# Moving the one-column instructions of a tile loop from GpSimd to VectorE

## The edit

`shared_weight` goes from GpSimd's list to VectorE's, one tile behind the logits, with a wait on `rtotal` and one multiplication in place of two. `extras` of tiles 5 to 7, which GpSimd had, are VectorE's as those of tiles 0 to 4 were. GpSimd keeps `mark_absent`, `scale_h` and `weigh_high`.

```diff
--- before.py
+++ after.py
@@ -25,7 +25,6 @@
 FIRST, HEAD = D + 2, 3 * D + 2
 
 AHEAD = 3
-LATE = 5
 PITCH = N + 16
 
 
@@ -141,7 +140,6 @@
         prob_ready = sem("prob_ready")
         empty_ready = sem("empty_ready")
         extra_ready = sem("extra_ready")
-        late_extra_ready = sem("late_extra_ready")
         total_ready = sem("total_ready")
         rtotal_ready = sem("rtotal_ready")
         weight_ready = sem("weight_ready")
@@ -351,27 +349,13 @@
                     pool.tensor_scalar(g_hi[:, t, :], hs[:, t, :], prob[:, t, H:H + 1], 1.0, ALU.mult, ALU.mult)\
                         .then_inc(g_hi_ready, 1)
 
-                def shared_weight(t):
-
-                    pool.tensor_scalar(weight[:, t:t + 1], prob[:, t, H:H + 1], rtotal[:, t:t + 1], 1.0, ALU.mult, ALU.mult)\
-                        .then_inc(weight_ready, 1)
-
-                def extras(t):
-                    c = slice(t, t + 1)
-                    pool.wait_ge(c_absent_ready, t + 1)
-                    pool.tensor_scalar(extra[:, c], c_absent[:, c], H / ABSENT, deg[:, c], ALU.mult, ALU.add)\
-                        .then_inc(late_extra_ready, 1)
-
                 for t in range(AHEAD):
                     mark_absent(t)
                 for t in range(NT):
-                    if t + 1 >= LATE and t + 1 < NT:
-                        extras(t + 1)
                     scale_h(t)
                     if t + AHEAD < NT:
                         mark_absent(t + AHEAD)
                     weigh_high(t)
-                    shared_weight(t)
                 add_gates()
                 subtract_gates()
                 round_gates()
@@ -637,13 +621,19 @@
                 def totals(t):
                     c = slice(t, t + 1)
                     dve.wait_ge(prob_ready, t + 1)
-                    dve.wait_ge(*((extra_ready, t + 1) if t < LATE else (late_extra_ready, t - LATE + 1)))
+                    dve.wait_ge(extra_ready, t + 1)
                     dve.tensor_scalar(total[:, c], prob[:, t, H:H + 1], extra[:, c], psum_[:, c], ALU.mult, ALU.add)\
                        .then_inc(total_ready, 1)
 
                 def invert(t):
                     dve.wait_ge(total_ready, t + 1)
                     dve.reciprocal(rtotal[:, t:t + 1], total[:, t:t + 1]).then_inc(rtotal_ready, 1)
+
+                def shared_weight(t):
+
+                    dve.wait_ge(rtotal_ready, t + 1)
+                    dve.tensor_scalar(weight[:, t:t + 1], prob[:, t, H:H + 1], rtotal[:, t:t + 1], None, ALU.mult)\
+                       .then_inc(weight_ready, 1)
 
                 def weigh_low(t):
 
@@ -671,8 +661,10 @@
                         invert(t - 1)
                     if t + 1 < NT:
                         own_column(t + 1)
-                    if t + 1 < LATE:
+                    if t + 1 < NT:
                         extras(t + 1)
+                    if one:
+                        shared_weight(t - 1)
                     if two:
                         weigh_low(t - 2)
```

## The computation

```python
h = x @ others_weight
e = u1[:, idx1] + u2[:, idx2]          # logits by pairs of nodes
e = jnp.where(e >= 0, e, ALPHA * e)
att = jnp.where(adj > 0, e, NEG_BIG)
att = jax.nn.softmax(att, axis=1)
out = jnp.einsum('bik,bkl->bil', att, h) + x @ self_weight
...
x = _layernorm(x + out)
# then 5 steps of:
m = adj @ h                            # both message matrices are adj
z = sigmoid([m, m] @ w3.T + h @ u3.T + b); r = sigmoid([m, m] @ w4.T + h @ u3.T + b)
h = (1 - z) * h + z * tanh([m, m] @ w5.T + (r * h) @ u5.T + b)
```

## Where the time went without the edit

| | before |
|---|---|
| median of 3 runs | 120.24 us (119.56 to 121.22) |
| profiled execution, its own time | 119.13 us |
| its span, slowest core | 117.3 us (all cores 116.3 to 117.3) |
| granted TensorE clock of the cores | 0.985 to 0.996 |
| PE busy (TensorE matmul) | 108.8 us, 93% of the span |
| DVE busy (VectorE) | 69.8 us, 59% |
| ACT busy (ScalarE) | 66.1 us, 56% |
| POOL busy (GpSimd) | 53.8 us, 46% |

### Its profile

The page is one execution under the profiler, slowest core; times in us unless marked ns, Lnnn a source line. Parts: engine busy times, 40 slices in busy tenths (PEclk is TensorE's granted clock), DMA queues, the critical chain, the costliest instruction groups (busy, mean ns, idle before and its releaser), DMA issues.

```text
span 117.3 us, 1738 instructions; the slowest of 8 cores (116.3 to 117.3 us)
## 1 busy us (share of the span) xinstructions
PE 108.8 (93%) x546; PEld 86.5 (74%) x546; DVE 69.8 (59%) x221; ACT 66.1 (56%) x143; POOL 53.8 (46%) x89
## 2 busy tenths in 40 slices
PE   6999999799999999999999999999999999999900
PEld 6988869587847887887777877778877788785700
DVE  1104989567993379722888426786157962347970
ACT  4018999572765887424767227683247832464970
POOL 3014689689544640970316910439304099536000
PEclk9999999999999999999999999999999999999995
DMA  3899999960000000000000000000000000000005
GB/s 73 185 316 330 327 311 390 398 241 11 0 3 6 0 0 0 0 0 0 0 3 0 6 0 0 0 0 0 0 0 0 6 0 0 0 0 0 0 0 179
DMA packets 3608, 8.16 MB, mean 70 GB/s; under 512 B 528, under 2 KB 1168, under 8 KB 3600
## 3 DMA queue, kind: packets, MB, share of 16 engines
q1 hardware_dynamic: 3456, 8.00, 21.0%
q10 hardware_dynamic: 144, 0.07, 0.2%
HBM read 5.44 MB, written 0.52 MB: 51 GB/s over the span
## 4 chain that ended last, share of the span: by engine, by line
PE 64%; DMA 10%; DVE 7%; POOL 4%; ACT 4%; SPq 4%; issue 3%; POOLq 0%; DVEq 0%
PE bank L987 30%; DMA adj_in<-adj_turned 10%; PE bank L1000 6%; PE bank L996 6%; PE bank L997 6%; PE bank L1057 4%; SPq L268 3%; PE bank L1008 2%; PE bank L1006 2%; PE bank L1015 2%; PE bank L1045 2%; PE bank L1041 2%; PE bank L1040 2%; ACT adj_in L568 2%; PE bank L1050 1%
## 5 line engine op out<-in xcount | busy, mean ns | idle before, releaser
L987 PE MATMUL bank<-adjT,hN_hi 128*128 128x512 f32 x80 | 24.1, 400 | 0.2 <-DVE hN_hi L704 0.2
L987 PE MATMUL bank<-adjT,hN_lo 128*128 128x512 f32 x80 | 23.2, 401 | 0.3 <-DVE hN_lo L709 0.3
L392 POOL TENSOR_TENSOR adj_in<-adj_in,hT 128x512 f32<-128x512 f32 x6 | 7.7, 1289 | 27.2 <-ACT adj_in L522 27.2
L987 PEld LDWEIGHTS bank<-adjT,hN_hi 128*128 128x128 f32 x80 | 14.8, 188 | 4.3 <-issue 0.9
L987 PEld LDWEIGHTS bank<-adjT,hN_lo 128*128 128x128 f32 x80 | 14.5, 188 | 3.8 <-DVE hN_lo L709 0.9
L750 DVE TENSOR_TENSOR m_lo<-bank,m_hi 128x512 fp32r<-128x512 f32 x10 | 6.9, 688 | 11.8 <-ACT m_hi L508 11.8
L508 ACT ACTIVATE m_hi<-bank 128x512 fp32r<-128x512 f32 x10 | 6.0, 600 | 13.1 <-PE bank L987 13.1
L996 PE MATMUL bank<-m_hi,gate_hi 128*128 128x512 f32 x29 | 12.6, 435 | 0.0
L1000 PE MATMUL bank<-m_lo,gate_hi 128*128 128x512 f32 x29 | 11.6, 399 | 0.0
L997 PE MATMUL bank<-m_hi,gate_lo 128*128 128x512 f32 x29 | 11.5, 395 | 0.0
L387 POOL TENSOR_TENSOR hT_lo<-hT,hT_hi 128x512 fp32r<-128x512 f32 x8 | 10.3, 1288 | 0.7
(11 more groups left out here) (142 smaller groups left out, 228.7 us busy)
## 6 DMA issues: line engine op xcount, KB each, us to landing
adj_in<-adj_turned SPq DMA_DIRECT2D x8, 512.0 KB, 10.3
adjT<-adj_in SPq DMA_DIRECT2D x8, 256.0 KB, 8.8
xT<-x_turned SPq DMA_DIRECT2D x1, 512.0 KB, 5.2
gate_in<-gate_w SPq DMA_DIRECT2D x1, 512.0 KB, 8.7
out<-adj_in SPq DMA_DIRECT2D x1, 256.0 KB, 2.5
head_in<-head SPq DMA_DIRECT2D x1, 128.0 KB, 5.0
out<-adj_in SPq DMA_DIRECT2D x1, 128.0 KB, 1.9
head_in<-head SPq DMA_DIRECT2D x1, 65.0 KB, 1.8
```

Of the source, the lines that this page charges most:

```text
L392: pool.tensor_tensor(rest[u], rest[u], before(n)[u][:], ALU.mult).then_inc(rest_ready[u], 1)
L987: i = pe.matmul(bM[o][:], part[k][:, q, :], adjT[:, k * HT + q, cols(o)], start=(first and part is parts[0] and q == 0), stop=(last and pa ...
```

## Timing with the edit

Change in run time: -0.64%.

| | before | after |
|---|---|---|
| median of 20 runs each | 120.30 us | 119.56 us |
| ratio, 95% interval | | 0.9936 [0.9906, 0.9965] |
| profiled execution, its own time | 119.13 us | 120.21 us |
| span of the cores in it | 116.3 to 117.3 us | 115.6 to 118.4 us |

A forecast was written before the change was run, and what follows sets the result against it. TensorE bounds the recurrent steps; before them the loop first follows the adjacency load, then GpSimd is late. Gain 0.4 us less 0.1 us net cost is 0.3: 120.24 - 0.3 = 119.9 us, 119.1 to 120.7 in 8 of 10 cases.

The forecast's parts named there:

- what lies behind the first statistics: From first statistics into the recurrent steps: VectorE's chain to the first low parts carries the 0.4 us gain on, nothing added.
- GpSimd late at the end of the loop: Behind the last load: without weights and extras GpSimd is idle when rtotal comes, and g_lo ends some 0.75 us sooner.
- TensorE as the next limit: Last tile's products: packed TensorE starts that group only 0.0 to 0.2 us sooner, so statistics gain 0.4 us.
- VectorE's new work: Tile loop: eight one-column instructions mostly fit VectorE's 0.99 us idle before the last c_absent; behind the last load 0.1 us net cost.
- The way to be slower: Three instructions ahead of the last logits and tile 5's g_lo, about 0.2 us each, delay TensorE's packed run 0.6 us: 120.8 us.

## Review

### Why the prediction was right, and the step that failed

**What the change does.** It takes eight shared weights and three late extras from GpSimd and gives them to VectorE. The kernel gained 0.77 us (ratio 0.9936, 0.9906 to 0.9965) where 0.3 us was forecast. The measured 119.56 us lies in the forecast range of 119.1 to 120.7, but the forecast gain lies below the measured interval of 0.42 to 1.13 us: the range was wide enough to take in a gain that the sum had left out.

**Main cause.** GpSimd is done earlier with its part of the tile loop, and that counts twice. (The times of this part are those of one core, the same in every kernel, counted from ScalarE's rounding of the third adjacency tile; TensorE's first gate matmul of the steps comes 24.09 us behind it before, and 23.49 us with the change, and from there to the end it is 80.1 and 80.0 us.) The first statistics of the norm come 0.31 us sooner after the third tile (14.08 instead of 14.39 us), and the stretch behind them shrinks by 0.29 us (9.41 instead of 9.70 us), because GpSimd's subtraction for the low part of the gate weights no longer runs beside a VectorE subtraction. When GpSimd did the same eleven instructions again, with results that nobody reads, and VectorE's part was as in the change, the gate matmul came at 24.13 us, and the gain of 0.60 us was gone (timed runs: ratio 0.9983, 0.9961 to 1.0004). Of the loop's 0.31 us, 0.08 us stayed even so, and the stretch behind it took 9.82 us, 0.12 us more than before.

**The step that failed: what lies behind the first statistics.** The prediction let the gain of the loop be carried into the steps by VectorE's chain and added nothing to it. Missing was the second gain, 0.29 us. In the kernel before, GpSimd's first gate_lo subtraction (low part of the gate weights, 1.01 us) ran 0.43 us into VectorE's first hN_lo subtraction (low part of the normed rows), and that took 0.72 us. With GpSimd's gate work 0.40 us further ahead of the first statistics they only touch, and it takes 0.42 us. The kernel before with nothing but that subtraction held until hN_lo was done had the same 0.29 us (9.41 us), with its loop unchanged. The changed kernel with GpSimd's subtraction held back, so that 0.79 us of it overlapped, had hN_lo at 1.08 us and no gain left (ratio 1.0005, 0.9963 to 1.0047). The profile before showed this: two instructions of one form and shape, 0.72 and 0.39 us, in VectorE's timeline just behind the loop.

The Trainium skill, page "SBUF — State Buffer", section "SBUF: two separate sides", says that a GpSimd operation that reads SBUF and a VectorE operation with two SBUF inputs compete for one pair of ports, which goes for the whole instruction to the one that starts first while the other stands still. By that rule an hN_lo subtraction that starts second should go on only when GpSimd's instruction ends, however much of it they share, and the traces agree: on one core hN_lo ended 0.29, 0.29 and 0.27 us behind the end of GpSimd's subtraction, with 0.43, 0.79 and 0.56 us shared (the kernel before, the changed one with the subtraction held back, the one in which GpSimd did its old work again). That is 0.13 to 0.15 us less than the 0.42 us that it takes alone; what it does of its work before the wait the traces do not show.

**GpSimd late at the end of the loop: right.** The last hs was forecast to follow the last rtotal at once, and the last g_lo to end some 0.75 us sooner. hs came 0.10 us behind rtotal, against 0.56 us before on the same core, and g_lo ended 1.32 us behind it instead of 2.09, so 0.77 us sooner. From the last rtotal to the first statistics it takes 1.72 us instead of 2.01.

**TensorE as the next limit: right, a little off in size.** The last group of products was to start 0.0 to 0.2 us sooner and to hold the statistics. It starts 0.16 us sooner (13.35 us behind the third tile's rounding instead of 13.51), and the statistics wait 0.40 us for it. They start 0.73 us behind the group's start, where about 0.5 us was assumed. So the gain there was 0.3 us and not the forecast 0.4.

**VectorE's new work: the reason was wrong, the size nearly right.** Most of it (eight instructions by the prediction's count, seven by the order of the list, as the last weight comes behind the last rtotal) was to vanish in an idle time of 0.99 us ahead of the last tile. That idle time belonged to one core with a late last load. On cores without a late load VectorE starts the logits of the sixth and seventh tile 1.68 to 1.69 us behind those of the tile before instead of 1.57 to 1.61, and ScalarE rounds the last tile 0.19 us later. The loss is made good at the eighth tile, 1.68 to 1.69 us instead of 2.00 to 2.01: VectorE had stood still for 0.47 us ahead of the g_lo that stands before the last logits, waiting for GpSimd's weight, and doesn't any more. The last rtotal comes 12.36 us behind the third tile's rounding, against 12.38. The net cost was 0.0 us, forecast 0.1. So the loop brought 0.31 us where the sum has 0.4 - 0.1 = 0.3, by two misses of 0.1 us that cancel and by an idle time that the prediction did not name: that agreement is luck.

**The way to be slower: didn't come.** 120.8 us needed the three instructions behind the last load to delay TensorE's packed run by 0.6 us. It starts 0.16 us sooner.

**More than was needed.** With the eight weights alone moved the ratio was 0.9937 (0.9899 to 0.9975), with the three extras alone 0.9946 (0.9901 to 0.999). On cores without a late load the gate matmul comes at 23.24 to 23.28 us with the weights alone, at 23.25 to 23.27 us with the extras alone (a fourth core 23.33), and at 23.48 to 23.50 us with both. After either half VectorE no longer stands still for GpSimd's weight ahead of the last logits, while VectorE, which paces the loop, pays for every instruction more. That either half is the better change by 0.2 us is what the traces suggest; the intervals of the timed runs overlap and do not show it. About 0.17 us of the median gain of 0.77 us is not in these 0.60 us, and the interval of the timed runs is wider than that.

### What to carry to other kernels

When work leaves an engine, follow that engine beyond the loop: the work behind it starts sooner, and may meet, or miss, something else. Look in the timeline of before for two instructions of one form with different times, and for what the other engine did beside the longer one. Read an idle time on several cores before counting on it, and measure a small change by stretches between fixed events on one core, since the loads move whole spans by more than it brings. Make sure that no load was late on that core in that stretch, and compare it with the other cores: on one core a late load hid 0.2 us of what moving the weights alone brings.

### What the runs showed of the hardware

- A VectorE subtraction with two operands in SBUF (128x256, 0.42 us alone) that starts under a GpSimd subtraction lasts until 0.27 to 0.29 us after GpSimd's ends: 0.72, 0.83 and 1.08 us with 0.43, 0.56 and 0.79 us shared. GpSimd's takes 1.00 to 1.02 us in all of them, and so pays nothing. In the kernel with the extras alone moved it took 0.61 us with 0.32 us shared, and with 0.13 us shared (core 6 of the changed kernel) 0.43 us. So the loss is the shared time less about 0.14 us. A division of bandwidth would have let hN_lo get further with a longer overlap, and its end would have come closer to GpSimd's; it didn't.
- VectorE's statistics pass, which reads one operand, from PSUM, doesn't suffer: in the kernel before two of them took 0.48 us together (from 27.09 us on core 1), wholly beside GpSimd's `gate_sum` addition (26.67 to 27.67 us), and in the changed kernel 0.50 us with 0.17 us shared.
- A one-column instruction takes GpSimd 0.26 to 0.29 us. At the end of the loop of the kernel before, core 1, its next instruction starts 0.22 or 0.23 us after the start of a weight and 0.35 us after that of an extra. VectorE takes 0.20 us for it but issues the next one after 0.12 us, as in the rows below of after, core 1.

```profile
24.52 0.21 DVE L596 TENSOR_SCALAR nlogit<-c_absent,own_logit 128x1 f32<-128x1 f32 x1
24.66 0.20 DVE L618 TENSOR_SCALAR extra<-c_absent,deg 128x1 f32<-128x1 f32 x1
24.78 0.20 DVE L635 TENSOR_SCALAR weight<-prob,rtotal 128x1 f32<-128x1 f32 x1
24.90 0.34 DVE L642 SCALAR_TENSOR_TENSOR g_lo<-bank,weight,g_hi 128x128 fp32r<-128x128 f32 x1
```
